# A two-phase attention kernel: phase two in steps of two tiles, with the residual stored by feature

## Chip, cores and metric

One core of a Trainium2 chip runs the kernel. The metric is the device time of one execution in microseconds (us); lower is better. Engines: PE (matrix products), DVE (vector), ACT (scalar), POOL (GpSimd), SP (issues DMAs).

## The reference

Input x is 2 x 1024 x 128, fp32. Two sandwich blocks follow one another; the second takes nearly all the time.

```python
x = x + layernorm(gla(layernorm(x)))          # phase one: gated linear attention
x = x + layernorm(ffn_stack(layernorm(x)))    # phases two and three

def ffn_stack(x):                              # 6 layers
    for i in range(6):
        x = attn_layer(shift_tokens(x), ...) + x     # the residual is the unshifted x ...
        x = ffn_layer(shift_tokens(x), ...) + x      # ... in both
    return x

def shift_tokens(t):                           # features 64..127 come from the token before
    a, s = split(t, 2, -1)
    return concat([a, pad(s)[:, :-1]], -1)

def attn_layer(x):                             # 16 heads of 64, windows of 32 tokens
    q, k, v = split(x @ Wqkv, 3)
    q, k = l2norm(q) * q_scale, l2norm(k) * k_scale
    q = q*cos*scale + rotate_half(q)*sin*scale ; k likewise with 1/scale
    sim = q @ k.T * 8, masked; keys: this window and the one before
    return softmax(sim) @ v @ Wo

def ffn_layer(x):                              # layernorm, 341 hidden columns
    a, gate = split(layernorm(x) * g + b) @ W1 + b1
    return a * gelu(gate) @ W2 + b2
```

Each residual addition is with x itself, unshifted.

## The kernel before

Three blocks run one after the other: `phase_one`, `phase_two`, `phase_three`. Phase two, 1.9 ms of the 2.05, works on tiles of 128 tokens. 16 tiles (2 batches x 8 positions) times 6 layers make 96 tiles; a `Tile` has a pair (position and layer) and a `seq` (the batch). The batches alternate, so tile n+2 is the next position of the same batch.

Each engine has a `step` that is run once a tile, in loops whose body is a pair. In one step each engine handles several stages of several tiles: `a` (projection of this tile), `t` (attention of the tile before, lag 1), `w` (output product, lag 2), `f` (feed forward, lag 3), `g` (last product and residual, lag 4), and `nxt` (the tile ahead). The order in every engine's queue is the order of the lines in its `step`; engines meet through counting semaphores only.

The stages of a tile, with the lines of the profile:

- POOL copies the residual to xcur (L796), makes the rotation table (L800). PE turns xcur to features by tokens, ACT writes it with the upper 64 rows one column later (L1034, L1035: the token shift). POOL splits it into x_hi (L822) and x_lo (L825).
- PE projects keys, queries (L862 to L864, banks 0 to 3) and values (banks 0 and 1 again): hi x hi, hi x lo, lo x hi, 512 columns each.
- ACT squares keys and queries (L1045). DVE forms the rotation products, three instructions a bank (L1181 to L1184). POOL adds them (L806, L836) and halves the squares' columns (L811). DVE sums the squares (L1310) and computes the reciprocal square root in a chain of twelve dependent small instructions, `link` (L1311 to L1318); then keys and queries are scaled, three quarters on POOL (L848) and one on DVE (L1326).
- PE turns them (L867), ACT evacuates kT and qbd (L1052, L1058). PE forms the scores (L931, L938), DVE maximum, difference (L1224, L1230), ACT exp (L1080), DVE sum and reciprocal (L1262, L1250), then the scaling to pn: first half on POOL (L831), second on DVE (L1257). PE turns pn, ACT writes pT (L1106), PE multiplies with the values (L1019), ACT writes oT (L1123), PE multiplies with Wo (L970).
- Feed forward: layernorm by DVE and POOL (L1216, L785, L787, L1270), PE W1 (L985), ACT gelu (L1133), DVE gating (L1195), PE W2 (L905), DVE adds the residual (L1206).

SP moves the values of a tile 32 rows down (vs from vn, L729 and L734) and loads the weights of the next layer.

## Time and profile before

| | us |
|---|---|
| median of 3 runs (2054.05 to 2055.77) | 2054.63 |
| the profiled execution | 2055.97 |
| its span, first to last instruction | 2054.2 |
| PE busy | 1772.3 (86%) |
| DVE busy | 1810.5 (88%) |
| ACT busy | 1603.6 (78%) |
| POOL busy | 1458.1 (71%) |
| mean granted clock of PE, as a share of 2.4 GHz | 0.968 |
| phase one, up to the first instruction of phase two | 153 |
| phase three, after the end of phase two at 2036.4 | 17.8 |

The profile lists, for each engine, instructions with start and duration, what a stretch of idle time ended with, and groups of instructions by line. Durations of neighbours on one engine overlap a little; the distance from start to start tells how long an instruction holds its engine.

### The profile page before, as it was taken

The page shows a single profiled execution, that of the slowest core. Times are in us where ns is not written, and L with a number is a line of the kernel's source. Part 1 is how long each engine was busy: PE and PEld are TensorE (multiplying, and loading weights), DVE is VectorE, ACT ScalarE, POOL GpSimd, SP SyncE. Part 2 cuts the span into 40 slices and gives each one's busy share as a digit, 9 for nine tenths or more (in the row PEclk, how much of TensorE's full clock was granted, in tenths as well). Part 3 has the DMA queues.
Part 4 walks back from the last instruction along what each step waited for, and adds up shares of the span by engine and source line. Part 5 has one row for each costly group of instructions (what it writes and reads, how often), then busy time and mean ns, then how long its engine had stood idle before and what let it go on. Part 6 is the DMA issues. An engine that isn't in the chain of part 4 may idle for free. (4 is left out here: it accounts for less than half of the span.)

```text
span 2054.2 us, 59707 instructions
## 1 busy us (share of the span) xinstructions
PE 1772.3 (86%) x20400; PEld 1443.1 (70%) x20400; DVE 1810.5 (88%) x4662; ACT 1603.6 (78%) x3240; POOL 1458.1 (71%) x1400
## 2 busy tenths in 40 slices
PE   6836899989999989999989999989999989999984
PEld 2325777777777777777777777777777767777773
DVE  6977999989999989999999999999999999998984
ACT  4015788888888888888888888888888888888882
POOL 3946777776777776777776777777777777777761
PEclk9967999999999999999999999999999999999996
DMA  5000110111110011110011111011111011110010
GB/s 161 0 1 19 32 30 23 31 61 31 41 29 25 27 61 31 41 31 28 23 61 31 41 31 28 23 61 33 38 31 28 23 61 38 34 31 28 23 30 21
DMA packets 43704, 72.94 MB, mean 36 GB/s; under 512 B 15044, under 2 KB 27730, under 8 KB 43410
## 3 DMA queue, kind: packets, MB, share of 16 engines
q1 hardware_dynamic: 43666, 72.48, 12.4%
q8 instruction: 19, 0.31, 0.1%
q14 instruction: 19, 0.16, 0.0%
HBM read 21.34 MB, written 1.05 MB: 11 GB/s over the span
## 5 line engine op out<-in xcount | busy, mean ns | idle before, releaser
L848 POOL TENSOR_TENSOR kq<-kq,inv 128x512 f32<-128x512 f32 x288 | 338.3, 1201 | 274.1 <-DVE inv L1318 274.1
L1106 ACT ACTIVATE pT<-PS 64x512 f32<-64x512 f32 x384 | 227.3, 592 | 116.2 <-PE PS L867 114.0
L862 PE MATMUL PS<-w_hi,x_hi 128*128 128x512 f32 x576 | 261.2, 454 | 33.0 <-DVE w_lo L1335 24.2
L806 POOL TENSOR_TENSOR kq<-kq,kq_sin 128x1024 f32<-128x1024 f32 x96 | 227.8, 2372 | 78.7 <-DVE kq_sin L1184 78.7
L1045 ACT ACTIVATE sqr<-PS 128x512 f32<-128x512 f32 x384 | 209.0, 599 | 85.8 <-DVE kq_sin L1184 57.8
L1181 DVE TENSOR_TENSOR kq<-PS,turn_tab 128x512 f32<-128x512 f32 x384 | 258.9, 674 | 3.7 <-PE PS L864 3.1
L811 POOL TENSOR_TENSOR sqr<-sqr 128x512 f32<-128x512 f32 x192 | 239.0, 1266 | 0.0
L938 PEld LDWEIGHTS PS<-kT,qbd 128*64 128x64 f32 x6144 | 194.9, 138 | 52.5 <-issue 52.5
L863 PE MATMUL PS<-w_lo,x_hi 128*128 128x512 f32 x576 | 231.3, 402 | 0.0
L864 PE MATMUL PS<-w_hi,x_lo 128*128 128x512 f32 x576 | 231.1, 401 | 0.0
L1058 ACT ACTIVATE qbd<-PS 64x512 f32<-64x512 f32 x384 | 226.4, 590 | 3.2 <-PE PS L867 0.8
L836 POOL TENSOR_TENSOR kq<-kq,kq_sin 128x1024 f32<-128x1024 f32 x96 | 227.4, 2368 | 0.0
L938 PE MATMUL PS<-kT,qbd 128*64 128x64 f32 x6144 | 221.4, 225 | 0.0
L1019 PE MATMUL PS<-pT,vs 128*64 128x64 f32 x3072 | 200.2, 229 | 20.6 <-ACT pT L1106 20.6
L1224 DVE TENSOR_REDUCE mx<-PS 128x8 f32<-128x512 f32 x192 | 132.8, 692 | 78.8 <-PE PS L938 69.2
L970 PEld LDWEIGHTS PS<-w_o,o_T 128*128 128x128 f32 x1536 | 195.1, 193 | 8.0
L970 PE MATMUL PS<-w_o,o_T 128*128 128x128 f32 x1536 | 198.8, 276 | 0.0
L867 PE MATMUL PS<-ident,kq 128*128 128x128 f32 x1536 | 192.9, 278 | 5.9 <-POOL kq L848 4.3
L867 PEld LDWEIGHTS PS<-ident,kq 128*128 128x128 f32 x1536 | 173.9, 142 | 27.9 <-POOL kq L848 6.6
L1019 PEld LDWEIGHTS PS<-pT,vs 128*64 128x64 f32 x3072 | 156.3, 138 | 49.8 <-ACT pT L1106 32.1
L1019 PE MATMUL PS<-pT,vn 128*64 128x64 f32 x3072 | 191.0, 223 | 0.0
L862 PEld LDWEIGHTS PS<-w_hi,x_hi 128*128 128x128 f32 x576 | 111.1, 193 | 86.9 <-DVE w_lo L1335 24.9
(147 smaller groups left out, 4549.1 us busy)
## 6 DMA issues: line engine op xcount, KB each, us to landing
vs<-vn SPq DMA_DIRECT2D x96, 384.0 KB, 3.3
vs<-vn SPq DMA_DIRECT2D x94, 128.0 KB, 2.3
wkq<-in_Wqkv SPq DMA_DIRECT2D x12, 512.0 KB, 4.9
w_v<-in_Wqkv SPq DMA_DIRECT2D x6, 512.0 KB, 6.5
w_o<-in_Wo SPq DMA_DIRECT2D x6, 512.0 KB, 4.5
w<-in_W SPq DMA_DIRECT2D x6, 341.0 KB, 2.9
X<-in_x SPq DMA_DIRECT2D x2, 512.0 KB, 4.3
ropes<-in_rope SPq DMA_DIRECT2D x1, 1024.0 KB
```

The lines of the kernel that those rows point to most:

```text
L806: nc.gpsimd.tensor_tensor(k, k, kq_sin[:, 0], ALU.add).then_inc(k_sum, 1)
L811: nc.gpsimd.tensor_tensor(part[:, :, 0:HALF], part[:, :, 0:HALF], part[:, :, HALF:DH], ALU.add).then_inc(sq_halved, 1)
L836: nc.gpsimd.tensor_tensor(q, q, kq_sin[:, 1], ALU.add).then_inc(q_sum, 1)
L848: nc.gpsimd.tensor_tensor(part, part, by.unsqueeze(2).to_broadcast([P, 8, DH]), ALU.mult).then_inc(hat, 1)
L862: nc.tensor.matmul(bank(b), hi, w_hi[:, columns], start=True, stop=False)
L863: nc.tensor.matmul(bank(b), hi, w_lo[:, columns], start=False, stop=False)
L864: return nc.tensor.matmul(bank(b), lo, w_hi[:, columns], start=False, stop=True)
L867: return nc.tensor.transpose(dst, src, ident[:, :])
L938: last = nc.tensor.matmul(bank(S_BANK + half)[rows:rows + 64, block_at * KEYS:(block_at + 1) * KEYS], qbd[:, h2, win].rearrange("p a i -> ...
L970: last = nc.tensor.matmul(bank(WO_BANK)[:, 0:DIM], oT[:, h2, :], wo[:, h2, :], start=(h2 == 0), stop=(h2 == PAIRS - 1))
L1019: last = nc.tensor.matmul(out[:, :, parity, :], values[:, h * DH:(h + 1) * DH], pT[:, 2 * (h // 4) + parity, h % 4, :, :], start=True, sto ...
L1181: nc.vector.tensor_tensor(kq[a.seq][:, n, h:h + 8], src, wide(cos, 8), ALU.mult)
```

## The change

**The residual** is kept turned: `XS` holds features on partitions and tokens in columns, the upper 64 features one column later, so that a slice of 128 columns is the shifted tile. `xm` (the residual after attention) has the same form for the two tiles of a pair. The copies and turns of the residual at each projection go; Wo and W2 products now give features by tokens, for 256 tokens at once. Phase one writes XS by four more turns of four tiles; phase three turns it back.

**Steps.** A step is still one tile (a half step, `a.seq` 0 or 1), but whatever belongs to the residual and to the feed forward is done once per pair: in the half step with seq 0 (even) layernorm, W1 but for the last chunk and gelu; in that with seq 1 (odd) the last chunk, W2, the residual addition, the Wo product and its addition. The reciprocal square root runs once a pair on 64 columns, its twelve links placed between other DVE instructions of the even half step, with intermediate values in a PSUM bank.

**Lags.** Attention `t` is now three half steps behind the projection, `v` (value projection) and `m` (scaling) two, `o` (product with the values) four; `w` two pairs, `f` and `g` three pairs. The order in all queues is new.

**Moved.** All scaling of keys and queries is on POOL; rotation products are two per matrix, over both banks, and POOL adds them in two halves; the key halo is on ACT; the table is made once a pair from a `rope_in` that SP loads for each pair. Banks: transposes of keys and queries use one bank each.

```diff
--- before.py
+++ after.py
...
+                for r, shift in ROW_HALVES:
+                    last = nc.scalar.activation(XS[r:r + 64, b, c + shift:c + shift + BANK],
+                                                bank(j)[r:r + 64, :], ACT.Copy)
...
+        for s in range(TILES - 4, TILES + 6):
             step(Tile(s // 2, s % 2))
...
+                whole, sines = kq[a.par][a.seq][:, n], kq_sin[:, n]
+                nc.gpsimd.tensor_tensor(whole[:, :, 0:HALF], whole[:, :, 0:HALF], sines[:, :, HALF:DH], ALU.add)
+                nc.gpsimd.tensor_tensor(whole[:, :, HALF:DH], whole[:, :, HALF:DH], sines[:, :, 0:HALF],
+                                        ALU.add).then_inc(done, 1)
...
+            def normalise(m, j):
+                for n, hat in enumerate((k_hat, q_hat)):
+                    part = kq[m.par][m.seq][:, n, 8 * j:8 * j + 8]
+                    by = inv[m.par][:, m.seq, n, 8 * j:8 * j + 8]
+                    nc.gpsimd.tensor_tensor(part, part, by.unsqueeze(2).to_broadcast([P, 8, DH]),
+                                            ALU.mult).then_inc(hat, 1)
+            def step(a):
+                nxt, m, t = a.lag(-1), a.lag(2), a.lag(3)
...
                 if a.live:
-                    k, q = kq[a.seq][:, 0], kq[a.seq][:, 1]
-                    pool.wait_ge(products, a.index * 4 + 2)
-                    nc.gpsimd.tensor_tensor(k, k, kq_sin[:, 0], ALU.add).then_inc(k_sum, 1)
+                    pool.wait_ge(k_turned, a.index + 1)
+                    add_turned(a, 0, k_sum)
+                    pool.wait_ge(k_squared, a.index * 2 + 2)
+                    halve_squares(0, k_halved)
+                if a.seq == 0 and f.live:
                     inverse_deviation(f)
...
+                if m.live:
+                    pool.wait_ge(norm_ready, m.pair + 1)
+                    pool.wait_ge(k_sum, m.index + 1)
+                    pool.wait_ge(q_sum, m.index + 1)
+                    normalise(m, 0)
+                if a.live:
+                    pool.wait_ge(q_squared, a.index * 2 + 2)
+                    halve_squares(1, q_halved)
                 if t.live:
...
+                if m.live:
+                    normalise(m, 1)
+                if nxt.live:
...
+                    nc.gpsimd.tensor_tensor(hi[:, :], whole, one[:, :].to_broadcast([P, P]),
+                                            ALU.mult).then_inc(x_rounded, 1)
+                    pool.wait_ge(x_rounded, nxt.index + 1)
                 if a.live:
-                    pool.wait_ge(products, a.index * 4 + 4)
-                    nc.gpsimd.tensor_tensor(q, q, kq_sin[:, 1], ALU.add).then_inc(q_sum, 1)
...
+                    pool.wait_ge(q_turned, a.index + 1)
+                    add_turned(a, 1, q_sum)
+                if nxt.live:
+                    nc.gpsimd.tensor_tensor(lo[:, :], whole, hi[:, :].bitcast(F32),
+                                            ALU.subtract).then_inc(x_split, 1)
+                if a.seq == 1 and ahead.live:
...
+                    nc.gpsimd.tensor_tensor(turn_tab[p][:, :, :, :], rope_in[p][:, :, :, :], sc,
+                                            ALU.mult).then_inc(tab_ready, 1)
...
+            def step(a):
+                v, t, o = a.lag(2), a.lag(3), a.lag(4)
+                w, f, g = a.back(2), a.back(3), a.back(3)
+                first_half, second_half = a.seq == 0, a.seq == 1
                 if a.live:
                     pe.wait_ge(x_split, a.index + 1)
+                    pe.wait_ge(w_split, a.layer * W_CHUNKS + 2)
+                    wait(pe, k_squared, a.index * 2)
+                    wait(pe, k_turned, a.index)
+                    wait(pe, v_out, (a.index - 2) * 2)
                     for j in range(2):
+                        project(a, j, j).then_inc(k_done, 1)
+                if o.live:
+                    pe.wait_ge(v_shifted[o.seq], (o.pair + 1) * 16)
+                    pe.wait_ge(q_squared, so_far(a) * 2)
+                    pe.wait_ge(q_turned, so_far(a))
+                    values(o, 0)
+                    values(o, 1)
+                if first_half and f.live:
+                    pe.wait_ge(xm_ready, f.pair + 1)
...
+                if second_half and g.live:
+                    pe.wait_ge(gelu_done, g.pair + 1)
+                    columns = (slice(0, TWO), slice(TWO, 2 * TWO))
+                    hidden(1, NCH - 1, LAST_BANK, columns[0])
+                    hidden(0, NCH - 1, LAST_BANK, columns[1]).then_inc(last_done, 1)
+                if t.live:
+                    pe.wait_ge(k_hat, t.index * 2 + 1)
+                    turn_heads(t, 0, 0).then_inc(tk_done, 1)
+                    pe.wait_ge(q_hat, t.index * 2 + 1)
+                    turn_heads(t, 1, 0).then_inc(tq_done, 1)
...
+                if a.live:
+                    project_q(0)
+                if t.live:
+                    pe.wait_ge(k_hat, t.index * 2 + 2)
+                    pe.wait_ge(tk_out, t.index * 2 + 1)
+                    turn_heads(t, 0, 1).then_inc(tk_done, 1)
+                if a.live:
+                    project_q(1)
+                if t.live:
+                    pe.wait_ge(q_hat, t.index * 2 + 2)
+                    pe.wait_ge(tq_out, t.index * 2 + 1)
+                    turn_heads(t, 1, 1).then_inc(tq_done, 1)
+                    pe.wait_ge(tk_out, t.index * 2 + 2)
+                    scores(t, 0)
+                    pe.wait_ge(tq_out, t.index * 2 + 2)
+                    scores(t, 1)
+                if second_half and g.live:
...
+                    pe.wait_ge(u_ready, g.pair + 1)
+                    pe.wait_ge(u_last_ready, g.pair + 1)
...
+                if v.live:
+                    pe.wait_ge(w_split, (v.layer + 1) * W_CHUNKS)
+                    pe.wait_ge(k_squared, so_far(a.lag(-1)) * 2)
+                    pe.wait_ge(k_turned, so_far(a.lag(-1)))
                     for half in range(2):
+                        project(v, half, 4 + half).then_inc(v_done, 1)
+                if second_half and w.live:
                     pe.wait_ge(wo_in, (w.layer + 1) * 16)
...
+                    pe.wait_ge(o_out, w.index * 2 + 4)
                     for h2 in range(PAIRS):
+                        last = nc.tensor.matmul(bank(WO_BANK)[:, 0:TWO], wo[:, h2, :],
+                                                oT[:, h2, :, :].rearrange("p b t -> p (b t)"),
                                                 start=(h2 == 0), stop=(h2 == PAIRS - 1))
                     last.then_inc(wo_done, 1)
+                    pe.wait_ge(xn_ready, f.pair + 1)
+                    for b in range(2):
+                        last = turn(bank(LN_BANK)[:, TWO + b * P:TWO + (b + 1) * P], xn[:, b, :])
+                    last.then_inc(xn_turned, 1)
+                if t.live:
+                    probabilities(t, 0)
...
+                    pe.wait_ge(xnT_ready, f.pair + 1)
+                    normed = a.back(1)
+                    if normed.live:
+                        pe.wait_ge(norm_ready, normed.pair + 1)
+                    for c in range(NCH - 1):
+                        last = hidden(1, c, GATE_BANK, chunk_columns(c))
+                    last.then_inc(gate_done, 1)
+                    for c in range(NCH - 1):
+                        last = hidden(0, c, UP_BANK, chunk_columns(c))
+                    last.then_inc(up_done, 1)
+                if t.live:
+                    probabilities(t, 1)
...
+                    wait(act, ss_done, a.index)
+                    for j in range(2):
+                        act.wait_ge(k_done, a.index * 2 + j + 1)
+                        squares(0, j, k_squared)
+                if o.live:
+                    if o.seq == 0:
+                        wait(act, wo_done, o.pair)
+                    outputs(o, 0)
+                    outputs(o, 1)
...
+                    gelu(g, NCH - 1, LAST_BANK, slice(0, TWO)).then_inc(gelu_last_done, 1)
+                if t.live:
...
+                    keys_out(t, 0)
+                    queries_out(t, 0)
+                    keys_out(t, 1)
+                    queries_out(t, 1)
+                if a.live:
+                    act.wait_ge(q_turned, a.index + 1)
...
+                        squares(1, j, q_squared)
+                if t.live and t.seq == 0:
+                    wait(act, warmed, t.pair)
                     nc.scalar.activation(warm[:, :], warm[:, :], ACT.Exp, scale=0.0).then_inc(warmed, 1)
+                if t.live:
+                    exponential(t, 0)
+                if a.seq == 0 and f.live:
+                    act.wait_ge(xn_turned, f.pair + 1)
+                    wait(act, last_done, f.pair)
+                    nc.scalar.activation(xnT[:, :], bank(LN_BANK)[:, TWO:2 * TWO], ACT.Identity,
+                                         scale=col(g_all, f.layer), bias=col(b_all, f.layer)).then_inc(xnT_ready, 1)
+                if t.live:
+                    exponential(t, 1)
+                if v.live:
+                    wait(act, v_halo[v.seq], v.pair * 16)
                     for half in range(2):
...
+                if t.live:
+                    act.wait_ge(s_done, t.index * 2 + 2)
                     wait(act, pv_done, t.index * 2)
+                    probabilities(t, 0)
+                    nc.scalar.activation(kT[t.seq][:, :, 0:WIN], kT[t.seq][:, :, P:P + WIN], ACT.Copy,
+                                         scale=col(first, t.lag(-2).pos)).then_inc(k_halo, 1)
+                    probabilities(t, 1)
+                if a.seq == 0 and f.live:
+                    act.wait_ge(gate_done, f.pair + 1)
+                    wait(act, u_last_ready, f.pair)
+                    for c in range(NCH - 1):
+                        last = gelu(f, c, GATE_BANK, slice(c * TWO, (c + 1) * TWO))
                     last.then_inc(gelu_done, 1)
...
+            def turn_keys(a, n, c, dst):
+                src = bank(2 * n, 2).rearrange("p (h e) -> p h e", e=DH)
+                return nc.vector.tensor_tensor(dst, src, wide(turn_tab[a.par][:, n, c, :]), ALU.mult)
+            def link(c, n):
+                if not c.live:
+                    return
+                if n > 0:
+                    dve.wait_ge(norm_chain, c.pair * (LINKS - 1) + n)
+                if n == 0:
+                    dve.wait_ge(ss_done, (c.pair + 1) * 2)
...
+                    ins = nc.vector.scalar_tensor_tensor(inv[c.par][:, :, :, :].rearrange("p b n h -> p (b n h)"),
+                                                         tmp, 1.5, y, ALU.add, ALU.mult)
+                    ins.then_inc(norm_ready, 1)
+                    return
...
+            def step(a):
+                t, w, f, g = a.lag(3), a.back(2), a.back(3), a.back(3)
+                c = a.back(1)
+                first_half, second_half = a.seq == 0, a.seq == 1
+                chained = first_half
+                if second_half and g.live:
...
+                if chained:
+                    link(c, 0)
                 if a.live:
+                    dve.wait_ge(tab_ready, a.pair + 1)
+                    dve.wait_ge(k_squared, a.index * 2 + 2)
+                    wait(dve, tk_done, (a.index - 3) * 2)
+                    wait(dve, k_sum, a.index)
+                    turn_keys(a, 0, 0, kq[a.par][a.seq][:, 0])
+                if chained:
+                    link(c, 1)
                 if a.live:
+                    turn_keys(a, 0, 1, kq_sin[:, 0]).then_inc(k_turned, 1)
+                if chained:
+                    link(c, 2)
+                if first_half and f.live:
+                    statistics(f)
+                if chained:
+                    link(c, 3)
...
+                if first_half and f.live:
+                    dve.wait_ge(ln_chain, f.pair + 1)
                 if a.live:
+                    dve.wait_ge(q_done, a.index * 2 + 2)
+                    wait(dve, tq_done, (a.index - 3) * 2)
+                    wait(dve, q_sum, a.index)
+                    turn_keys(a, 1, 0, kq[a.par][a.seq][:, 1])
+                if chained:
+                    link(c, 4)
+                if first_half and f.live:
+                    aggregate(f)
+                if chained:
+                    link(c, 5)
...
+                if a.live:
+                    turn_keys(a, 1, 1, kq_sin[:, 1]).then_inc(q_turned, 1)
+                if chained:
+                    link(c, 6)
+                if t.live:
+                    maxima(t, 0)
+                if chained:
+                    link(c, 7)
+                if t.live:
+                    differences(t, 0)
+                if chained:
+                    link(c, 8)
+                if t.live:
+                    maxima(t, 1)
+                if chained:
+                    link(c, 9)
+                if t.live:
+                    differences(t, 1)
+                if chained:
+                    link(c, 10)
+                if first_half and f.live:
+                    normalise(f)
+                if chained:
+                    link(c, 11)
+                if t.live:
+                    sums(t, 0)
+                if second_half and g.live:
+                    add_hidden(g)
+                if t.live:
+                    reciprocals(t, 0)
+                    sums(t, 1)
+                if second_half and w.live:
+                    add_attention(w)
+                if t.live:
+                    reciprocals(t, 1)
+                if t.live:
+                    dve.wait_ge(sum_chain, t.index * 4 + 4)
...
+                    nc.vector.tensor_tensor(pn[:, 8:BLOCKS, :], exponents(1), over_keys(1, er),
+                                            ALU.mult).then_inc(p_ready[1], 1)
                 if a.live:
+                    dve.wait_ge(k_halved, a.index + 1)
+                    dve.wait_ge(q_halved, a.index + 1)
```

## Rows read from the trace of the kernel before

**Rows 1.** Windows: stretch, length; busy PE, PEld, DVE, ACT, POOL; clock, DMA, GB/s.

```profile
1000.00:1018.85 18.85, 17.25 (x211) 14.40 (x210) 17.06 (x46) 16.25 (x33) 14.19 (x15) 1.00 0.10 28
1018.85:1037.70 18.85, 17.29 (x212) 14.47 (x211) 17.20 (x46) 16.26 (x33) 14.20 (x15) 1.00 0.33 111
```

**Rows 2.** The longest entry in the list of waits: total us, times, longest.

```profile
POOL kq L848 <- DVE inv L1318: 274.1, 96, 3.0
```

**Rows 3.** Timeline of POOL, one step: start, us, line, out<-in, count [idle before].

```profile
1016.18 3.50 POOL L848 TENSOR_TENSOR kq<-kq,inv 128x512 f32<-128x512 f32 x3 [2.86 <-DVE inv L1318]
...
1021.15 2.37 POOL L806 TENSOR_TENSOR kq<-kq,kq_sin 128x1024 f32<-128x1024 f32 x1 [0.54 <-DVE kq_sin L1184]
1023.48 2.48 POOL L811 TENSOR_TENSOR sqr<-sqr 128x512 f32<-128x512 f32 x2
...
1027.33 0.55 POOL L787 TENSOR_TENSOR rstd<-vareps,minus_half 128x1 f32<-128x1 f32 x1
1027.85 0.40 POOL L822 TENSOR_TENSOR x_hi<-xs,one 128x128 fp32r<-128x128 f32 x1
1028.33 0.46 POOL L825 TENSOR_TENSOR x_lo<-xs,x_hi 128x128 fp32r<-128x128 f32 x1
1028.74 1.04 POOL L831 TENSOR_TENSOR pn<-ex,er 128x512 f32<-128x512 f32 x1
```

**Rows 4.** Single lines from 300 to 1900 us: count, duration in ns min/median/max.

```profile
L848 POOL TENSOR_TENSOR kq<-kq,inv x250: 1039/1046/1577, 307.8 to 1899.8; 128x512 f32<-128x512 f32 x125
L1326 DVE TENSOR_TENSOR kq<-kq,inv x84: 1562/1567/1570, 307.8 to 1899.9; 128x512 f32<-128x512 f32 x84
```

**Rows 5.** The line of a 1024-column product out of PSUM, in phase one.

```profile
L411 DVE TENSOR_TENSOR kv<-PS,vT x16: 1195/1196/1211, 38.9 to 104.6; 128x1024 f32<-128x1024 f32 x16
```

**Rows 6.** Timeline of PE, the same step.

```profile
1018.85 1.98 PE L867 MATMUL PS<-ident,kq 128*128 128x128 f32 x16
...
1030.34 1.49 PE L985 MATMUL PS<-xnT,w 128*128 128x128 f32 x12
1031.67 0.60 PE L867 MATMUL PS<-ident,pn 128*128 128x128 f32 x4
...
1033.55 0.34 PE L1019 MATMUL PS<-pT,vs 128*64 128x64 f32 x4 [0.20 <-ACT pT L1106]
...
1034.73 0.49 PE L862 MATMUL PS<-w_hi,x_hi 128*128 128x512 f32 x1
...
1036.21 0.39 PE L862 MATMUL PS<-w_hi,x_hi 128*128 128x512 f32 x1
```

**Rows 7.** Timeline of DVE, the same step.

```profile
1023.90 0.69 DVE L1224 TENSOR_REDUCE mx<-PS 128x8 f32<-128x512 f32 x1
1024.62 0.69 DVE L1230 TENSOR_TENSOR ex<-PS,mx 128x512 f32<-128x512 f32 x1
...
1028.13 0.40 DVE L1270 TENSOR_SCALAR xn<-PS,mv,rstd 128x128 f32<-128x128 f32 x1
...
1034.70 0.19 DVE L1318 SCALAR_TENSOR_TENSOR inv<-tmp,inv 128x32 f32<-128x32 f32 x1
```

**Rows 8.** Timeline of ACT, the same step.

```profile
1020.52 0.62 ACT L1052 ACTIVATE kT<-PS 128x512 f32<-128x512 f32 x1
1020.99 1.20 ACT L1058 ACTIVATE qbd<-PS 64x512 f32<-64x512 f32 x2
...
1034.14 1.28 ACT L1133 ACT_TABLE_LOAD   x1
...
1036.68 0.60 ACT L1045 ACTIVATE sqr<-PS 128x512 f32<-128x512 f32 x1
```

**Rows 9.** The line of the projection over the whole run: first and last start.

```profile
L862 PE MATMUL PS<-w_hi,x_hi x576: 389/448/797, 161.1 to 1985.8; 128*128 128x512 f32 x192
```

**Rows 10.** Timeline of PE near the start of phase two.

```profile
178.07 1.12 PE L867 MATMUL PS<-ident,kq 128*128 128x128 f32 x4 [3.15 <-POOL kq L848]
```

**Rows 11.** The window around it: PE busy, granted clock, DMA share, GB/s.

```profile
172.00:180.00 8.00, 4.52 (x19) 0.83 0.08 27
```

1060 lines of the change are left out of this document (490 added, 570 removed).

## The prediction

> **What bounds the kernel now.** I read the windows first, then the waits, then one step of the timeline on each engine. Two neighbouring steps of phase two last 18.85 us each, with PE busy 17.3, DVE 17.1, ACT 16.3 and POOL 14.2 us [rows 1]; 96 such steps are 1809.6 us of the 2054.2 us span, and 244.6 us are all the rest. No engine alone is the bound. The list of waits shows the knot: POOL waits 2.9 us a step for DVE's reciprocal square root (274.1 us in 96 waits) [rows 2], and only then scales the keys and queries that PE turns next; DVE itself is full meanwhile. So in the new kernel I look for the ring of waits that closes from one step to the next, and not only at sums of busy time.
>
> **What each engine sheds (one half step, one tile).** I count starts to starts, since neighbours overlap by 0.06 to 0.1 us.
>
> DVE: a product over 1024 columns out of PSUM lasts 1.20 us [rows 5] and holds the engine 1.13, so the four rotation products cost 4.5 where twelve shorter ones cost 5.0. The 1.57 us scaling of the last eight query heads [rows 4] goes to POOL, the twelve links (0.19 us each [rows 7], 2.7 us a tile with their gaps) run once per pair between other work (12 of 0.13: 0.8 us a tile), the key halo goes to ACT, the bias add is folded in, three gated products per pair cost 0.5 a tile for 0.8. Sum: 4.5 turning, 0.8 links, 2.4 maxima and differences, 1.6 sums, reciprocals and one probability scaling of 0.6, 1.1 squares, 1.7 feed forward and residual: about 12.7 us.
>
> ACT: four small copies and two halo copies go; table loads of 1.28 us [rows 8] fall from two a tile to two a pair, because the gelu of one half step runs on into the last gelu of the next. The key halo comes in at some 0.4 us. 16.3 becomes about 13.5 us.
>
> PE: the column counts of all products stay. Output and feed forward products have 256 moving columns instead of 128, at the same price per column: twelve at 128 columns take 1.33 us start to start [rows 6], half as many at 256 the same. Two of four residual transposes go (0.25 us). 17.3 becomes 17.0 us. If PE alone were the bound, that would be all there is to win over the 18.85.
>
> POOL: rotation adds are now two halves of 512 columns, in the strided form of the squares' halving, 2.48 us for two [rows 3]; one of 1024 took 2.33. Four scalings of 1.0 us each (median 1.05, start to start 1.0; only those beside DVE's scaling last 1.58 [rows 4], and that one goes) replace three that took 3.44. Deviations and the table are made once a pair, the residual copy goes. Sum 14.0 us, about as before. The Trainium skill (GPSIMD Engine Reference, Specifications) says that POOL shares its SBUF interface with VectorE where that has two SBUF inputs. By that rule the four scalings cost 4.0 and not 6.3 us, and the row agrees.
>
> **Where the stalls go: the ring.** PE begins half step a with the key projection of tile a, for which it waits for x_lo of tile a. POOL makes x_lo of tile a+1 only at the end of half step a: behind the rotation add of the queries of a, both scalings of tile a-2, and the probabilities of a-3. And POOL begins half step a with a wait for the turned keys of a. So the ring is closed within one half step. I lay it out from PE's start at 0.
>
> The way to POOL: six matmuls, 1.48 us start to start, the last ends at 1.65 [rows 6]; ACT squares the second bank (0.6) to 2.3; DVE now waits for both squares, and its two wide products end at 4.75; POOL starts at 4.8. Before, the first rotation product began when the first bank was there, and POOL did x_lo of the next tile before pn and the query add [rows 3]. POOL's chain from there: key add 2.46, halving 1.23, two scalings 2.0, halving 1.23, pn 1.0, two scalings 2.0, x_hi 0.36, query add 2.46, x_lo 0.43 [rows 3]: 13.2 us. **The ring without any stall** is 18.0 us in an odd half step and 18.9 us in an even one (0.8 more for the deviations): 36.9 us a pair, against 37.7 now. That is the most the new order can win, unless POOL's additions are cheaper than their rows.
>
> Two waits in that chain are not empty. **Even half step.** The first two scalings (tile a-2, of the pair before) wait for link 11 of that same pair, and this link stands in DVE's queue of the same half step, behind the deferred rotation, maxima, differences and the normalisation. PE: key projection, values 2.2 (half of them 1.18), two residual transposes, eight head transposes 1.0, first query bank 0.7, four transposes, second bank [rows 6]: done at 7.0. ACT keeps pace: outputs, key evacuation 0.5 and query evacuation 1.2 [rows 8] let the next group of transposes start at 5.6. DVE then: query product 1.13, link, aggregates, link, product: 9.8; maximum, difference, maximum, difference at 0.6 each with four links of 0.13: 12.8; normalisation two of 0.32 and two links: 13.8 [rows 7]. POOL was there at 9.5 and stands for 4.3 us. Behind that wait are the two scalings themselves, the query halving, pn, two more scalings, x_hi, the query add and x_lo: 9.5 us, to 23.3, with handovers **23.5 us**. PE, ACT and DVE wait with it, for PE's next key projection heads its queue.
>
> **Odd half step.** No link wait. But POOL waits for the squares of the queries (ACT now does these only after DVE's products, 11.2 us; POOL free at 10.5), and then for the first reciprocal: exp after the table load (12.5 to 13.1), sum 13.8, residual sum of the pair 0.66, reciprocal: 14.7. Behind it 6.3 us: pn, two scalings, x_hi, query add, x_lo: **21.1 us**. PE's own queue (wo and y2 of the pair are both here) needs about 19.5 us, since prob(1) waits for a pn that stands behind the residual sum for wo; that is under the ring.
>
> So a pair takes 44.6 us instead of 37.7, 48 pairs 2140.8 us.
>
> **The rest.** Phase two starts some 2.5 us earlier: transposing X moves into phase one, the first key projection was at 161.1 [rows 9]. The first half steps lack scaling, scores and feed forward (12.5, 12.5, 18 and 20 us); they save about 27 us against full ones where those of before saved 5. The drain is longer by two half steps: 91 us by the same laying out from the last key projection on, 62 before (1974.8 to phase two's end at 2036.4), +29. Layer changes: six chunks are rounded and split as before, +-0. Phase three has copies, transposes and a pipelined deviation: +-1. The rest is 244.6 - 2.5 - 22 + 29 = 249 us. Span 2390; the profiled run was 1.8 us above its span and 1.3 us above the median, so the median comes to **2390 us**.
>
> **Costs that the trace does not show.** DVE's links on a PSUM bank: between 0 and 0.19 us; I take 0.13, since they do not wait for one another; only 12 a pair, so +-25 us. The 64-row additions of 256 columns with register addresses: 0.33 each, or 0.29 as the 128-column ones; under 5 us. SP's queue: rope loads come behind vs shifts and behind a table that is one pair ahead, a whole pair of slack, so 0; if a load were late, its 2 to 4 us would show once a pair (up to +190). DVE's add_attention waits for wo: pn(1), the squares' sum and the next half step's start are queued behind it; in my laying out they end 1.2 us before x_lo, so 0, and at most 1 us a pair. Clock: in an even half step PE works only 0.25 us between about 11.8 and 18.1 us. After 3.15 us of idleness the trace shows four transposes at 1.12 us instead of 0.60 [rows 6], granted clock 0.83 in that stretch, so partly at 1.2 GHz [rows 10, 11]. Then prob, hidden and the gelu end 2 us later; POOL has 3 us of slack in the odd half step, so most of it hides: 0, and up to 2 us a pair (+96) if the key projection is caught too. The Trainium skill (TensorE: Matmul & The Clock Gate, Part 1) has the clock at 1.2 GHz after idleness and 2.4 GHz after sustained work; by it this falls regularly. That is the rival below.
>
> **Rivals.**
> 1. Ring with both waits, as above: 2390, own range 2330 to 2460. Chance 0.66.
> 2. The same ring, but waits shorter, as PE and DVE get to the queries by 1 to 2 us sooner (values and transposes overlap more than their rows): 41.5 us a pair, 1992 + 249 = 2240, range 2200 to 2330. Chance 0.14.
> 3. The clock falls in every pair and takes the key projection with it: 47 us a pair, 2256 + 249 = 2505, up to 2600. For it: the idle stretch; against it: work before the projection wakes the clock. Chance 0.12.
> 4. Other side: both waits vanish, since POOL runs late enough for link 11 and the reciprocal. Then the ring of 36.9 us decides, 1771 + 249 = 2020 us, and it is faster than 2054 from 37.6 us a pair on. Against it: POOL can't run late without PE running late, for x_lo opens the half step. Chance 0.04.
> 5. POOL's ops are cheaper than their rows and PE is the bound: 34.0 us a pair, 1632 + 249 = 1881. Against it: the same forms are in the trace. Chance 0.04.
>
> **Numbers.** 2260 to 2500 holds all of 1, half of 2 and half of 3: 0.79, about 8 in 10. Under 0.2% (4 us) this kernel can't be told from no change. Faster 0.08 (4 and 5), same 0.01, slower 0.91.
>
> **What would show it.** POOL's scaling line waits about 4 us for DVE's inv in 48 places and not 96; POOL's pn waits about 2 us for DVE's er in every second half step; PE's key projection waits for POOL's x_lo in nearly all, 2 us and more, and is named in the waits as the longest. Key projections are 23 and 21 us apart in turn; DVE and ACT are busy about 60% of the span, POOL 65%, PE 75%. Scalings on POOL are all 1.05 us. I am wrong if the key projection finds x_lo ready, or if half steps are alike.

## The result, and the profile after

The changed kernel takes **2515.9 us** (2514.4 to 2520.0), the one before, measured beside it, 2055.0: ratio 1.225, interval 1.2225 to 1.2267. I had forecast 2390, 2260 to 2500. The direction was right, the size was not, and the range missed by 16 us. Rival 3 (the clock falls in each pair and takes the key projection with it: 47 us a pair, 2505) is what came: a pair lasts 47.7 us.

Busy time of each engine on the page, and the granted clock in tenths:

```profile
span 2517.3 us, 51156 instructions
...
PE 1929.3 (77%) x18608; PEld 1505.5 (60%) x18608; DVE 1483.9 (59%) x2890; ACT 1381.9 (55%) x2438; POOL 1451.3 (58%) x1497
...
PEclk9967888888888888888888888888888888888897
```

DVE at 59%, ACT at 55% and PE at 77% are about as forecast (60, 60 and 75); POOL, at 58% and not 65%, is busy for some 28 us of a pair, as laid out, but the pair is longer. The third line is new: the clock is at 0.8 to 0.9 of full speed through all of phase two, and the mean over the span went from 0.968 to 0.855.

The waits (total us, times, longest), which answer to [rows 2]:

```profile
POOL kq L848 <- DVE inv L1276: 198.6, 48, 6.1
...
PE PS L927 <- POOL x_lo L903: 119.1, 50, 11.4
...
POOL pn L882 <- DVE er L1307: 75.1, 49, 14.0
```

The scaling on POOL waits 4.1 us in 48 places, where it waited 2.9 in 96: as forecast. POOL's pn waits for the reciprocal in 49 places, 1.3 us each but for one of 14.0 (forecast: about 2). The key projection waits for x_lo in 50 places and not in nearly all, and this wait is the tenth of the list where I had forecast the longest. In the odd half steps PE is ready only when x_lo is: its last transpose of the half step before ends some 0.1 us behind x_lo.

The windows of one odd and one even half step, from one key projection to the next, beside [rows 1]:

```profile
1017.60:1039.50 21.90, 18.31 (x198) 14.82 (x198) 14.20 (x22) 16.36 (x29) 13.70 (x15) 0.97 0.21 56
1039.50:1065.50 26.00, 20.11 (x185) 15.87 (x186) 13.41 (x31) 11.46 (x21) 14.66 (x17) 0.76 0.08 21
```

The even half step has a clock of 0.76: about half of it at 2.4 GHz, the rest at 1.2. The starts of x_lo on POOL, the operation that releases the key projection, give the same lengths (26.4, 21.7 and 26.1 us):

```profile
990.66 0.46 POOL L903 TENSOR_TENSOR x_lo<-XS,x_hi 128x128 fp32r<-128x128 f32 x1
1017.02 0.45 POOL L903 TENSOR_TENSOR x_lo<-XS,x_hi 128x128 fp32r<-128x128 f32 x1
1038.69 0.46 POOL L903 TENSOR_TENSOR x_lo<-XS,x_hi 128x128 fp32r<-128x128 f32 x1
1064.74 0.45 POOL L903 TENSOR_TENSOR x_lo<-XS,x_hi 128x128 fp32r<-128x128 f32 x1
```

PE's timeline over that pair shows how the clock gets there:

```profile
1007.57 0.44 PE L932 MATMUL PS<-ident,xn 128*128 128x128 f32 x2 [1.79 <-DVE xn L1324]
1012.20 1.11 PE L932 MATMUL PS<-ident,pn 128*128 128x128 f32 x4 [4.20 <-POOL pn L882]
1013.11 3.62 PE L946 MATMUL PS<-xnT,w 128*128 128x256 f32 x8
1016.52 1.06 PE L932 MATMUL PS<-ident,pn 128*128 128x128 f32 x4
1017.62 0.66 PE L927 MATMUL PS<-w_hi,x_hi 128*128 128x512 f32 x1
1018.12 0.39 PE L928 MATMUL PS<-w_lo,x_hi 128*128 128x512 f32 x1
...
1036.91 0.66 PE L932 MATMUL PS<-ident,pn 128*128 128x128 f32 x4 [1.64 <-DVE pn L1436]
1039.53 0.79 PE L927 MATMUL PS<-w_hi,x_hi 128*128 128x512 f32 x1 [1.96 <-POOL x_lo L903]
1040.12 0.63 PE L928 MATMUL PS<-w_lo,x_hi 128*128 128x512 f32 x1
1040.55 0.63 PE L929 MATMUL PS<-w_hi,x_lo 128*128 128x512 f32 x1
...
1042.39 0.48 PE L984 MATMUL PS<-pT,vs 128*64 128x64 f32 x4
...
1045.22 0.33 PE L984 MATMUL PS<-pT,vn 128*64 128x64 f32 x4
```

Two stretches are slow. In the even half step, behind waits of 1.8 and 4.2 us, four transposes take 1.11 and eight hidden products 3.62 us. At the end of the odd half step PE waits 1.6 us, transposes for 0.7, and waits 2.0 us for x_lo; then the products of the key projection start 0.43 us apart, where those of 1018.12 and after start 0.23 apart. The low level lasts through the projection and nearly all of the values: 14 of their 16 groups of four start 0.21 us apart, to 1045.2, where those of the odd half step start 0.12 apart. Six products at 0.20 us more and 14 groups at 0.09 more are the 2.5 us by which this half step is too long. The Trainium skill (TensorE: Matmul & The Clock Gate, Part 1) has 1.2 GHz after idleness and 2.4 GHz after sustained work; these rows agree.

POOL's timeline shows the two laid-out half steps:

```profile
1007.89 2.04 POOL L848 TENSOR_TENSOR kq<-kq,inv 128x512 f32<-128x512 f32 x2 [4.24 <-DVE inv L1276]
...
1024.59 1.29 POOL L835 TENSOR_TENSOR kq<-kq,kq_sin 128x512 f32<-128x512 f32 x1 [6.96 <-DVE kq_sin L1249]
...
1032.77 1.04 POOL L882 TENSOR_TENSOR pn<-ex,er 128x512 f32<-128x512 f32 x1 [1.17 <-DVE er L1307]
```

and DVE's the same stretch:

```profile
1007.43 0.21 DVE L1276 SCALAR_TENSOR_TENSOR inv<-PS,guess 128x64 f32<-128x64 f32 x1
...
1031.40 0.98 DVE L1345 SCALAR_TENSOR_TENSOR XS<-PS,b_all,xm 64x256 f32 x2
1032.41 0.20 DVE L1307 RECIPROCAL er<-es 128x8 f32<-128x8 f32 x1
...
1048.96 1.22 DVE L1249 TENSOR_TENSOR kq<-PS,turn_tab 128x1024 f32<-128x1024 f32 x1 [2.15 <-issue]
```

Even: from PE's start at 991.60, link 11 comes after 15.8 us (forecast 13.8; the projection and the values ahead of it are slow), and POOL needs 9.6 us from there to the end of x_lo (forecast 9.5). Odd: from 1017.62 the reciprocal comes after 14.8 us (forecast 14.7). So everything behind the late point is as laid out; what is late is the way to link 11. In the next even half step DVE's first query product starts 9.4 us behind PE's start at 1039.53, forecast 7.0.

### The profile page after: what moved, and what is told of

The parts are those of the page before. It is cut to its first block and busy times, and to the rows that moved or that the text cites. A ratio compares the mean times of both kernels' runs of the same rounds, so it can differ in the third digit from the quotient of the medians.

```text
span 2517.3 us, 51156 instructions
## 1 busy us (share of the span) xinstructions
PE 1929.3 (77%) x18608; PEld 1505.5 (60%) x18608; DVE 1483.9 (59%) x2890; ACT 1381.9 (55%) x2438; POOL 1451.3 (58%) x1497
## 5 line engine op out<-in xcount | busy, mean ns | idle before, releaser
L835 POOL TENSOR_TENSOR kq<-kq,kq_sin 128x512 f32<-128x512 f32 x192 | 244.4, 1273 | 627.5 <-DVE kq_sin L1249 620.1
L848 POOL TENSOR_TENSOR kq<-kq,inv 128x512 f32<-128x512 f32 x384 | 392.8, 1045 | 198.6 <-DVE inv L1276 198.6
L1249 DVE TENSOR_TENSOR kq<-PS,turn_tab 128x1024 f32<-128x1024 f32 x192 | 235.1, 1224 | 352.9 <-ACT sqr L1107 223.2
L932 PE MATMUL PS<-ident,pn 128*128 128x128 f32 x768 | 162.3, 350 | 272.2 <-POOL pn L882 197.6
L1284 DVE SCALAR_TENSOR_TENSOR u<-PS,b_all,ge 128x256 f32<-128x256 f32 x144 | 65.1, 477 | 412.0 <-ACT ge L1148 411.9
L932 PEld LDWEIGHTS PS<-ident,pn 128*128 128x128 f32 x768 | 120.1, 181 | 313.4 <-POOL pn L882 209.6
L984 PE MATMUL PS<-pT,vs 128*64 128x64 f32 x3072 | 245.5, 261 | 0.8 <-ACT pT L1141 0.8
L836 POOL TENSOR_TENSOR kq<-kq,kq_sin 128x512 f32<-128x512 f32 x192 | 244.8, 1275 | 0.0
L984 PE MATMUL PS<-pT,vn 128*64 128x64 f32 x3072 | 235.8, 254 | 0.0
L1249 DVE TENSOR_TENSOR kq_sin<-PS,turn_tab 128x1024 f32<-128x1024 f32 x192 | 233.1, 1214 | 0.0
L946 PE MATMUL PS<-xnT,w 128*128 128x256 f32 (+1 forms) x576 | 226.2, 555 | 2.8 <-ACT ge L1148 2.0
```

The source lines that it names most:

```text
L835: nc.gpsimd.tensor_tensor(whole[:, :, 0:HALF], whole[:, :, 0:HALF], sines[:, :, HALF:DH], ALU.add)
L836: nc.gpsimd.tensor_tensor(whole[:, :, HALF:DH], whole[:, :, HALF:DH], sines[:, :, 0:HALF], ALU.add).then_inc(done, 1)
L848: nc.gpsimd.tensor_tensor(part, part, by.unsqueeze(2).to_broadcast([P, 8, DH]), ALU.mult).then_inc(hat, 1)
L932: return nc.tensor.transpose(dst, src, ident[:, :])
L984: last = nc.tensor.matmul(out[:, :, parity, :], val[:, h * DH:(h + 1) * DH], pT[:, 2 * (h // 4) + parity, h % 4, :, :], start=True, stop=T ...
L1249: return nc.vector.tensor_tensor(dst, src, wide(turn_tab[a.par][:, n, c, :]), ALU.mult)
```

## Experiments

The theory: a ring closes through POOL's last operation, x_lo, once per half step; it has two waits in it (link 11, the first reciprocal), and the clock, falling behind PE's idle stretches, lengthens it. The rival for each run: the time is bound elsewhere, and the edit does nothing. Idle products in some of these kernels add work whose results nobody reads.

**1. x_lo out of the ring.** On POOL, the wait for the residual and x_hi go to the front of the half step, x_lo right behind the key addition.

```diff
+ hi <- x                    # ahead of the key addition
  add_turned(a, 0, k_sum)
+ lo <- x - hi
  halve_squares(0, k_halved)
  ...
- hi <- x
  add_turned(a, 1, q_sum)
- lo <- x - hi
```

> Edit on the new kernel: POOL makes x_hi at the head of its half step and x_lo behind the first key add, a whole half step ahead of use, and not at the end. The ring through x_lo is cut; the one through pn and the turned probabilities on PE stays. Theory (the ring through POOL's tail sets the step): PE's key projection of the even half steps no longer stands 2.0 us for x_lo; if the clock then also stays at 2.4 GHz there, 2.4 us more fall away, so 43.5 to 45.9 us a pair for 47.9 and 2310 to 2420 us. In the odd ones PE was ready at the same moment as x_lo, so they gain nothing. Rival (x_lo is late, but PE's or DVE's own order is the bound): within 10 us of 2516.

Measured: 2303.9 us, ratio to before 1.121 (1.118 to 1.124). That is 212 us less, 6 us beyond the lower end of the theory's range (2310 to 2420), and far from the rival: x_lo closes the ring. The pair goes from 47.7 to some 43 us.

**2. Idle products in the odd half step**, around the second transposes of the probabilities.

```diff
+ pe.wait_ge(q_squared, ...); pe.wait_ge(q_turned, ...)
+ 5 x matmul(bank(2), ident16, masks 512 columns)
  probabilities(t, 1)
+ 6 x matmul(bank(2), ident16, masks 512 columns)
```

> Edit on the new kernel: PE does 5 spare products before the last turned probabilities of every odd half step and 6 behind them, into a bank that nothing reads then, so that it is busy in the 1.6 and 2.0 us in which it stood. Nothing else is changed. Theory (the even half step is 2.4 us longer than laid out since the key projection and the values run at 1.2 GHz after that idle time): the granted clock in the first 6 us of even half steps is 1.0, the half step 23.5 us for 26.0, the whole 2516 - 48 x 2.4 = 2400 us. Rival (the slow stretch is handover from POOL or PSUM traffic): 2510 to 2530 us, and the projection as slow as before.

Measured: 2431.7, ratio 1.183 (1.180 to 1.187); 84 us less for more work on PE, and 32 us above the 2400 of the theory. So the clock is a cause, and not only a companion. The trace (42 pairs, from the ninth tile on) says where the 32 us went. In 28 even half steps the projection's products are at the higher level, 0.23 us apart, and the half step lasts 23.5 us, just as laid out, where it lasted 26.0. Five others stand at a change of layer. In the remaining nine the projection starts 1.9 to 2.4 us after x_lo was there, the lower level follows in eight of them, and the half step lasts 26.8 us: nine times 3.3, or 30 us. The changed kernel has no such start. I return to them under run 12.

**3. POOL halves the squares of the queries ahead of the wait for link 11** (even half step).

```diff
+ if a.live and a.seq == 0: wait q_squared; halve_squares(1, q_halved)
  if m.live: wait norm_ready ...; normalise(m, 0)
- if a.live: wait q_squared; halve_squares(1, q_halved)
+ if a.live and a.seq == 1: wait q_squared; halve_squares(1, q_halved)
```

> Edit on the new kernel: in even half steps POOL halves the squares of the queries before it waits for the reciprocal square root, not behind it. Theory (link 11 ends that wait and all of POOL's work behind it counts in full): 1.2 us a pair less, 2516 - 58 = 2458 us, and POOL's wait for inv falls by 1.2 us in 48 places. Rival (the wait has slack, PE's queue or the clock is the bound of the even half step): 2505 to 2520 us.

Measured: 2440.1, ratio 1.187 (1.184 to 1.191): 76 us less, where 58 were expected. What POOL does inside the wait is saved behind it; the clock rose too, from 0.855 to 0.881 over the span, and how much of the rest that explains is not shown.

**4. All twelve links in a row** at the front of DVE's even half step.

```diff
- chained = first_half
+ chained = False
- if chained: link(c, 0)
+ if first_half:
+     for n in range(LINKS): link(c, n)
```

> Edit on the new kernel: DVE does all twelve links of the reciprocal square root one behind the other at the head of the even half step, where it stood 5 us for the squares, instead of between its other work up to the normalisation. Theory (the even half step is long because POOL waits for link 11): POOL's wait for inv vanishes, the reciprocal of the exponentials decides next, 3.5 us later than POOL gets there; even half step 22.5 us for 26.0, the whole 2516 - 48 x 3.5 = 2350 us. Rival (POOL's work itself is the bound, or the clock alone): 2450 us or more.

Measured: 2372.0, ratio 1.154 (1.151 to 1.157): 144 us less, where 168 were expected, and the wait for link 11 is out of the list. By the starts of x_lo the even half step fell from 26.1 to 21.9 us at the median, but the odd one rose from 21.6 to 22.8: PE now stands for x_lo ahead of it too, and in 30 of 42 odd half steps the first 6 us have a clock of 0.72 to 0.76. Now POOL's pn waits for the reciprocal in both half steps:

```profile
PE PS L927 <- POOL x_lo L903: 227.5, 90, 10.6
...
POOL pn L882 <- DVE er L1307: 185.2, 91, 14.0
```

**5. Both (1 and 4).**

> Both edits together: x_hi of the next tile at the front of POOL's half step and x_lo right behind the key addition, and the twelve links of the norm in a row at the front of DVE's even half step. Theory (a ring closed through POOL's last operation, lengthened by the link wait and by the clock that falls behind PE's idle stretches): with x_lo early the half step ends where PE's own queue ends, at the second group of probability transposes. In the kernel with the links first, that point was 19.0 us behind the key projection's start in an even half step and 21.3 us in an odd one, with some 1.2 to 1.7 us of each spent at the lower clock: 37 to 40 us a pair, 48 of them and 219 us of rest: 1995 to 2140 us, likeliest 2070. Rival (the two edits alone bring 4.4 and 3.0 us a pair for reasons that overlap, the ring is not what they open): about the better of the two alone, 2260 to 2310 us. If they merely add: 40.4 us a pair, 2160.

Measured: 2211.6, ratio 1.076 (1.073 to 1.079). Better than the better of the two alone by 92 us, so the rival falls, but above the theory's range (1995 to 2140); mere adding (2160) misses too. The pair lasts 41.0 us at the median, a little over 19.0 + 21.3 with nothing off: I had taken 1.2 to 1.7 us each off for a clock that stays up, and it did not (transposes 1.11, hidden 3.62 us in its even half step). The rest was larger besides, below.

**6. And the attention addition behind the second probability scaling.** In the odd half step DVE's wait for wo no longer stands ahead of the scaling of pn.

```diff
- if second_half and w.live: add_attention(w)
  reciprocals(t, 1)
  pn <- PS * er
+ if second_half and w.live: add_attention(w)
```

> As the kernel with both edits, and DVE's attention addition (with its wait for wo) moved behind the second probability scaling in the odd half step. Theory: the 1.7 us for which PE stood for that scaling in the odd half step go, 48 times; 80 us less than the kernel with both edits, about 1990 us (1930 to 2060), and with less idleness the clock stays up more often. Rival (the reciprocal for POOL's scaling ends the half step, not DVE's scaling; the attention addition then only moves): within 20 us of the kernel with both edits.

Measured: 2168.1, ratio 1.055 (1.053 to 1.057): 43 us less, half of what I had put down; the rival (within 20 us) falls. Between key projections, at the median, the odd half step fell by 2.0 us, from 20.1 to 18.1, until PE's own queue had no gap left, but the even one rose from 20.7 to 21.9. Its windows (odd, then even):

```profile
999.20:1017.00 17.80, 17.59 (x198) 14.37 (x197) 12.32 (x19) 13.52 (x25) 10.85 (x13) 1.00 0.14 36
1017.00:1038.90 21.90, 17.05 (x187) 13.55 (x186) 16.36 (x35) 13.74 (x25) 17.85 (x20) 0.84 0.09 25
```

PE is busy for 17.6 of 17.8 us in the one and for 17.1 of 21.9 in the other, at a clock of 0.84.

**7. Hidden products ahead of the transposes of the probabilities** in PE's even half step. **8.** The same, with the inverse deviation one operation earlier on POOL.

```diff
- probabilities(t, 0)
  hidden(1, c, ...); hidden(0, c, ...)
+ probabilities(t, 0)
  probabilities(t, 1)
```

> As the kernel with x_lo early, links first and the attention addition last, and in PE's even half step the eight hidden products stand ahead of both groups of probability transposes instead of between them. In that kernel's even half step (21.9 us, beside 17.8 for the odd one) PE stood 1.9 us for xn and 2.8 us for pn; the hidden products, 3.6 us at a mostly lower clock, came behind. Theory (PE's own queue behind two short waits sets the even half step): the products fill the wait for pn and up to 3.3 us of 21.9 go; ACT's copies behind the transposes come only 1.4 us earlier, since they follow each other in any case, so 1.4 to 2.3 us a pair: 2060 to 2100 us, likeliest 2080. Rival (POOL's or ACT's queue sets the even half step already): within 20 us of the kernel without this edit, about 2168.

> As the previous one, and POOL makes the inverse deviation ahead of the halving of the key squares: the norm's input comes up to 1.2 us sooner, but DVE has its differences before it. Theory: xn 0.6 us earlier, with it the hidden products and the transposes: 0 to 0.6 us a pair, 0 to 30 us under the previous one. Rival (POOL stands for the moments, and pn comes later): 0 to 30 us over it.

Measured: 2115.2, ratio 1.030 (1.027 to 1.034), and 2118.0, 1.030 (1.029 to 1.032). The swap brings 53 us, less than the 68 to 108 I expected: the even half step falls from 21.9 to 19.5 us, the odd one rises from 18.1 to 19.5. The hidden products still take 3.61 us, at the lower level. The deviation is worth nothing here.

**9. Idle products in the even half step** on top of 7: seven ahead of the transposes of xn, four behind.

```diff
+ 7 x matmul(bank(2), ident16, masks 512 columns)
  turn xn
+ 4 x matmul(bank(2), ident16, masks 512 columns)
  hidden(1, c, ...); hidden(0, c, ...)
```

> As the one with the hidden products first, and idle products (16-bit, 512 columns, to a bank that is free then, their results unused) in PE's even half step: seven ahead of the wait for xn, four behind the transposes of xn. They do no useful work. Theory (the clock falls behind the idle stretch of the even half step and lengthens what follows by some 1.5 to 2 us): hidden products and transposes at the higher clock, 0.5 to 1.5 us a pair less, 25 to 70 us under the one without them. Rival (the clock does not matter there, or the additional products delay what they stand ahead of): the same time, or up to 50 us more.

Measured: 2076.6, ratio 1.010 (1.008 to 1.012): 39 us less, PE's timeline with hidden products in 1.97 us where they took 3.61:

```profile
1026.44 1.68 PE L1082 MATMUL PS<-masks,ident 128*128 x7
1028.45 0.44 PE L933 MATMUL PS<-ident,xn 128*128 128x128 f32 x2 [0.32 <-DVE xn L1335]
1028.72 1.03 PE L1082 MATMUL PS<-masks,ident 128*128 x4
1029.75 1.97 PE L947 MATMUL PS<-xnT,w 128*128 128x256 f32 x8
1031.73 1.09 PE L933 MATMUL PS<-ident,pn 128*128 128x128 f32 x8
...
1037.66 1.09 PE L947 MATMUL PS<-xnT,w 128*85 128x256 f32 x4 [1.00 <-ACT ge L1159]
```

The last line names the next wait: gelu, behind a table load on ACT.

**10. The table of gelu loaded early,** in ACT's idle stretch ahead of the copies of the probabilities. **11.** The same, and the copy of the key halo behind both copies instead of between them.

```diff
+ if a.seq == 0 and f.live: activation(warm_gelu, first[:, 0:1], Gelu, scale=0)
  copy pT (first half)
- copy key halo                       # 11 only
  copy pT (second half)
+ copy key halo                       # 11 only
```

> As the kernel with hidden products first and idle products, and ScalarE loads the table of gelu early: a gelu of one column stands ahead of the copies of the even half step's probabilities, where ACT stood idle 1.4 us. Theory: in that kernel the 1.28 us load stood between the last copy and the gelu, and the gelu, the squares of the next keys, DVE's products and PE's last hidden chunk (which waited 1.0 us for it) followed; they all come 1.0 to 1.3 us sooner, once a pair: 2015 to 2030 us. Rival (another engine's queue holds the pair at 37.4 us): 2065 to 2077 us.

> As the previous one, and ACT's copy of the key halo (0.5 us) stands behind both copies of the probabilities instead of between them, in every half step. Theory: the second half of the values, the gelu and the squares come 0.3 to 0.5 us sooner in both half steps: 0.5 to 1.0 us a pair, 25 to 48 us under the previous one. Rival: they were not late there, 0 to 10 us.

Measured: **2022.8**, ratio 0.984 (0.983 to 0.986), as expected, and **2019.3**, 0.982 (0.981 to 0.984); the halo is worth 3.5 us and not 25. So the two-tile order, with its queues rearranged, is 1.8% faster than the kernel before.

**12. The changed kernel with idle products in both half steps:** the edit of 2, and of 9 with 7 and 16.

> The changed kernel with idle products (16-bit, 512 columns, results unused) in both half steps: 5 and 6 around the second transposes of the probabilities in the odd one, 7 and 16 around the transposes of xn in the even one, where PE stood 1.8 and 4.2 us. They do no useful work. Theory (all that my layout of the ring missed is the clock): what I laid out for a clock that stays up, 44.6 us a pair, 48 of them and 219 us: 2360 us (2340 to 2385). Rival (the idle stretches of the even half step delay only what POOL's x_lo hides): as with the idle products of the odd half step alone, 2420 to 2440 us.

Measured: 2455.0, ratio 1.193 (1.190 to 1.196). Neither number. The clock is up (0.955 over the span), and yet it is 23 us slower than run 2. The starts of x_lo on POOL show a pair in which the layout holds:

```profile
1010.74 0.46 POOL L903 TENSOR_TENSOR x_lo<-XS,x_hi 128x128 fp32r<-128x128 f32 x1
1034.37 0.45 POOL L903 TENSOR_TENSOR x_lo<-XS,x_hi 128x128 fp32r<-128x128 f32 x1
1055.76 0.46 POOL L903 TENSOR_TENSOR x_lo<-XS,x_hi 128x128 fp32r<-128x128 f32 x1
```

The windows of the same two half steps:

```profile
1011.75:1034.95 23.20, 19.77 (x207) 13.91 (x208) 13.32 (x31) 13.78 (x24) 14.39 (x17) 1.00 0.09 24
1034.95:1056.30 21.35, 20.41 (x209) 15.75 (x209) 14.20 (x22) 14.53 (x26) 13.43 (x15) 1.00 0.13 33
```

In the pair that these rows show, with the clock at 1.00, the half steps last 23.6 and 21.4 us by x_lo; 23.5 and 21.1, 44.6 a pair, were forecast. But only 16 of 42 pairs last 44.5 to 45.0 us, and 25 last over 46. Two things do it.

First, the late projections of run 2. They stand in the same nine places here, start 1.9 to 2.3 us after x_lo was there with nothing named that they wait for, and cost 24 us. In one of them (window 1151.00 to 1177.90: clock 0.94) the lower level follows:

```profile
1153.05 0.54 PE L927 MATMUL PS<-w_hi,x_hi 128*128 128x512 f32 x1 [2.34 <-issue]
1153.39 0.63 PE L928 MATMUL PS<-w_lo,x_hi 128*128 128x512 f32 x1
```

The lists of waits of run 2 (first line) and of this run (second) have them, with one more place; that of the changed kernel has no such line:

```profile
PE PS L927 <- issue: 24.3, 10, 2.7
PE PS L927 <- issue: 23.7, 10, 2.6
```

Second, the odd half steps. The idle products of the even half step keep the clock up there, but they change nothing of its length: 23.5 us at a clock of 1.00, where run 2 has 23.5 at 0.85. PE only gets to its end sooner, and then stands 2.5 to 2.6 us for x_lo, right ahead of the projection that opens the odd half step (in run 2 at most 1.3 us). In 18 of 42 odd half steps the lower level comes then, with a clock of 0.72 to 0.76 over their first 6 us, and they last 22.9 us instead of 21.4: 27 us in all. In run 2 no odd half step has less than 0.94 there. One of the 18, where the level falls between the fourth product and the sixth:

```profile
848.53 0.49 PE L927 MATMUL PS<-w_hi,x_hi 128*128 128x512 f32 x1 [2.56 <-POOL x_lo L903]
...
849.33 0.40 PE L927 MATMUL PS<-w_hi,x_hi 128*128 128x512 f32 x1
849.56 0.60 PE L928 MATMUL PS<-w_lo,x_hi 128*128 128x512 f32 x1
849.95 0.63 PE L929 MATMUL PS<-w_hi,x_lo 128*128 128x512 f32 x1
```

Those 27 us, less 6 that the nine late starts cost less here than in run 2, are nearly the 23 between the two runs. Why the level falls in 18 of these half steps and not in the other 24 is not shown.

## Why the prediction was wrong, and where it was right

**The ring: right.** Runs 1, 3 and 4 each take one piece out of it and gain; where the clock is up in both projections and nothing else is late, the pair lasts 44.5 to 45.3 us (28 of 42 pairs in run 2), and 44.6 was forecast. Both waits are where I put them: link 11 with 4.1 us (forecast 4.3) and, in the odd half step, the reciprocal at 14.8 (14.7). POOL's tails measured 9.6 and 6.4 us (9.5 and 6.3), its scalings 1.045 us on average and no longer 1.58 beside DVE's. The sum behind "even 23.5, odd 21.1" holds but for the clock.

**The step that failed: the clock term,** "0, and up to 2 us a pair (+96) if the key projection is caught too". It was sized at 0. I looked at one idle stretch, the one of the even half step, and argued that POOL's slack hides it. That stretch does hit only what is hidden: with its clock at 1.00 in run 12 the even half step is as long as with 0.85 in run 2. The other one, 1.6 and 2.0 us at the end of the odd half step, I had laid out myself (PE's own queue at 19.5 us, x_lo at 21.1) without asking what it does to the clock. The key projection is the first link of the ring, nothing hides it, and the even half step became 26.0 instead of 23.5: +2.5 us, 48 times, 120 us. Run 2 gave 84 of that back, net of the 30 us of its late starts. With the odd half step at 21.6 for 21.1 (handover 0.4 us from x_lo to PE, residual additions 0.98 us for 0.66) the average pair was 47.7, not 44.6.

**The rest: 229 us, not 249.** 91 half steps behind the first four last 2169.2 us, 47.67 a pair; 2517.3 less 48 of these is 228.9. Against 244.6 before: start +0.6 (forecast -2.5; the first projection is at 161.7), first half steps -21.7 (forecast -22: they last 14.3, 15.3, 19.3 and 19.8), drain +34.2, phase three -0.9, and layer changes -27.9 (forecast 0). For the drain I had forecast +29, as 91 us less 62 from the last projection to the end of phase two; measured are 100.8 and 61.6. But one half step of this is already among the 48 pairs, a longer one than before, so that my two numbers should have counted as +26 or so. The layer changes were the main miss. Before, the 95 intervals from 161.1 to 1974.8 were 22.9 us longer than 95 times 18.85 although the first saved 5, so the five layer changes and their neighbours cost about 28. In the changed kernel two pairs at a layer change last 95.4 us, as two others do: what a layer change costs disappears in the ring's slack. As the ring is opened it comes back: the two pairs at a change last 88.0 for 82 in run 5 and 84 for 75 in run 9, 6 and 9 us in each of five places.

The two misses have opposite signs, and that they offset each other is luck: +3.07 x 48 = +147 and -20 make the 127 us between 2390 and 2517.

**The chances.** Rival 3 had 0.12, on the ground that "work before the projection wakes the clock". In the odd half step that work is 0.7 us between two waits. The rows for it were in the trace: four transposes at 1.12 us behind 3.15 us of idleness [rows 10], clock 0.83 [rows 11]. The range was also drawn too low for its own rivals: "half of 3" was to lie in 2260 to 2500, though the number of rival 3 is 2505 and its range goes up from there.

**Left open.** Why nine projections start late in runs 2 and 12. The kernel and the traces narrow it down: the nine places are those where PE's loop over four half steps jumps back to its start within a layer (nine of its ten jumps; at the tenth, in the last layer, nothing is late). At each of the nine, in both runs, one packet of the instruction queue q8 starts 2.9 to 3.4 us before the projection and another within 0.6 us of it, which no other projection outside the layer changes has. In the changed kernel the same nine jumps have neither these packets nor the delay. In all, q8 has 179 packets in run 2 and 184 in run 12, 96 in the changed kernel, 104 in run 9 and 19 before. So late instructions, in a loop made longer by the idle products, fit these rows, but are not shown as the cause: no run shortens the loop, and run 9 adds as many products with only 104 packets.

## What to carry to other kernels

Lay out a ring from start to start, as here, but put PE's idle stretches on the same drawing: where two of them stand ahead of the operation that opens the ring, price that operation at the lower clock level from the start. Products in place of idleness are worth it only where the ring does not hide them: in the odd half step 11 of them made the kernel 84 us faster; with 23 more in the even one PE's wait only moved ahead of the next projection, and the kernel was 23 us slower than with the 11 alone. Before a lag between stages is made longer, look for what its last operation releases: here the same change, with x_hi and x_lo early, the links in a row, products in place of idleness and the table loaded ahead, went from 22% slower to 1.8% faster. Costs that a slow ring hides (a layer change here) return as soon as it is opened, so gains do not add up.

## What the runs showed of the hardware that I had not expected

- Behind idle stretches of 1.6 and 2.0 us with 0.7 us of work between them, the lower level held from the projection's start at 1039.5 to 1045.2, nearly to the end of the values; products that nobody reads bought 84 us in run 2 and 39 in run 9.
- Behind a wait of 2.5 to 2.6 us the level fell in 18 of 42 odd half steps of run 12 and held in 24.
- PE started nine key projections 1.9 to 2.4 us late with nothing named that it waited for, in runs 2 and 12, each where its loop jumps back and packets run on the instruction queue.
- A gelu of one column moves its 1.28 us table load to where ACT is idle; the copies between load and use did not undo it (run 10, -54 us).
